# A cap made by a two-element scan in place of a three-operand vector instruction, inside a 256-step recurrence

## The chip, the cores and the metric

The kernel runs on the eight cores of one Trainium2 chip, one launch. Each core computes one of the eight sequences of the batch. The metric is the device time of the slowest core in microseconds. All arithmetic that matters here is in 32-bit floats. The engines are called PE (matrix), DVE (vector), ACT (scalar functions), POOL (general) and SP (issues DMAs).

## What is computed

The reference is a sandwich: half a six-layer local-attention network, then a memory recurrence, then the same half network again, each on the layer-normed activations. Only the middle part is touched:

```python
def _ln2(M):
    mu = jnp.mean(M, axis=(-2, -1), keepdims=True)
    var = jnp.mean((M - mu) ** 2, axis=(-2, -1), keepdims=True)
    return (M - mu) * jax.lax.rsqrt(var + EPS_LN)

def step(M, kv):
    k_t, v_t = kv
    v_pred = jnp.einsum('bf,bfd->bd', k_t, M)
    surprise = jnp.linalg.norm(v_t - v_pred, axis=-1, keepdims=True)
    delta = k_t[:, :, None] * v_t[:, None, :]
    M = M + eta_c[None, :, None] * surprise[:, :, None] * delta
    return (_ln2(M), None)
```

It runs over 256 tokens. The 64 x 128 memory `M` is never updated token by token in the kernel. The surprise and the variance of a step follow from a handful of scalars (inner products of keys, values and the memory), so the kernel carries these scalars through the 256 steps and folds the memory itself only once in 16 steps.

## The kernel before

**Stages.** The first network runs from 0 to 284 us, the preparation of the recurrence to 303 us, the recurrence (the scan stage) to 584 us, the second network to the end. Every engine's instructions stand in a fixed, hand-written order, and engines meet on counting semaphores. There is no scheduler.

**One step of the recurrence.** Each quantity stands once per partition, the same on all 128 partitions. Step t does the following.

- DVE, `scan_dve`: waits for `scan_ready` and makes the row of results, `res` (line 557), ten numbers, by a scan over 10 elements (each element is the one before times a factor, plus a term).
- DVE: brings the answers of the following tokens up to date, `fac` (a three-operand instruction issued through the helper on line 529, its operand lies in PSUM). In some of the 16 positions of a chunk it then does an extra piece of the fold: `e_scaled`, `m`, `fac` (L546), or the reciprocal `f`.
- ACT, `scan_act`: waits for `scanned` and takes the square root of one element of the row, `root` (line 662).
- DVE: waits for `root_done` and makes `cap`, the minimum of (an element of the row times the root) and another element of the row. It is one instruction on one element per partition, with a three-operand form whose middle operand, the root, is read from memory as a scalar of each partition:

```python
stt(g.cap[:, :], now[:, TWICE_P:TWICE_P + 1], g.root[:, t % 4:t % 4 + 1], now[:, X_AT:X_AT + 1], ALU.mult, ALU.min)
```

- ACT: waits for `capped` and makes the square root of (element minus cap), written to twenty places of `w_rows` (line 669). It signals `scan_ready`.
- DVE, right behind `cap`: `carry` (line 518) waits for `coef_full`, multiplies 4 elements into a PSUM bank `bank_o`, and `polynomials` (line 525) runs a scan over 40 elements into `poly`. It signals `scan_ready` too. The row of the next step needs both signals.

**The coefficients.** `coef_full` comes from PE. When the `fac` instruction of step t is done, POOL (line 754) multiplies products into row t + 2 of `terms`, and PE (line 641, two passes, a matrix of ones as the second operand) sums them into `bank_o` for step t + 2. The carry that is issued in step t + 1 needs this. So the way by POOL and PE has somewhat more than one step of time.

**What else PE does.** In positions 0, 8, 10, 12 and 14 of a chunk of 16 steps, PE runs a piece of the next answers (line 607, two passes, 92 to 174 columns) directly behind the line-641 product of that position and ahead of the next one. In positions 2, 4 and 6 it runs a small product of the fold (lines 619, 624, 628). In position 14 POOL rescales the row by a second instruction (line 760) before it signals PE, since the units change at the border of the chunk.

Of the kernel before, what the change touches and what calls it, by code (L numbers as in the profile page):

```python
# [8 lines left out]
ACT = mybir.ActivationFunctionType  # L9
# [5 lines left out]
CORES, SEQ, DIM = 8, 256, 128  # L15
# [86 lines left out]
def build(nc, xT, w_qkv, w_o, w_1, w_2, smalls, scales, mem_w, consts, out, stacks=STACKS):  # L102
    ctx = ExitStack()
    with ctx:
        def sb(name, shape, dt=F32):
            return ctx.enter_context(nc.sbuf_tensor(name, shape, dt))
# [75 lines left out]
        STEPS = 16  # L182
        NCH = SEQ // STEPS
# [5 lines left out]

        RESULTS, SLOTS = 10, 4  # L190
        ROW = RESULTS * SLOTS
        U_AT, TAU_AT, X_AT, TWICE_P = 2, 3, 7, 9

        T_S, T_R, T_XS, T_X1, T_X0, T_2VZ, T_P = 3, 5, 19, 21, 24, 35, 37
        BY_CARRY, BORDER, PRODUCTS = 11, 16, 6
# [3 lines left out]
        def mid_buffers():  # L199
            alloc = ExitStack()  # L200

            def sb(name, shape):
                return alloc.enter_context(nc.sbuf_tensor(name, shape, F32))
            return dict(
                fac=sb("fac", [128, PAIRS_HELD, FACTORS]), w_rows=sb("w_rows", [128, 2 * STEPS + 1, ROW]), carry=sb("carry", [128, SEQ + 1, 2, 2]),
                terms=sb("terms", [128, SEQ + 2, ROW]),
                yn=sb("yn", [128, SEQ]), msq=sb("msq", [128, SEQ]), mlog=sb("mlog", [128, SEQ]), mrs=sb("mrs", [128, 2, SEQ]),
                neg=sb("neg", [64, 2, SEQ]), qT=sb("qT", [64, SEQ]), vT=sb("vT", [128, SEQ]), mem_T=sb("mem_T", [128, SEQ]),
                ke=sb("ke", [64, PAIRS_HELD, 2]), e32=sb("e32", [64, NCH, ROWS]), va=sb("va", [128, NCH, ROWS]),
                kk=sb("kk", [64, SEQ]), ee=sb("ee", [64, SEQ]), vsq=sb("vsq", [128, SEQ]), ones=sb("ones", [128, 128]),  # L210
                na=sb("na", [128, SEQ]), t1=sb("t1", [128, SEQ]), t2=sb("t2", [128, SEQ]), t3=sb("t3", [128, SEQ]), t4=sb("t4", [128, SEQ]),  z1=sb("z1", [128, SEQ]), z2=sb("z2", [128, SEQ]), ze2=sb("ze2", [128, SEQ]), kk2=sb("kk2", [64, SEQ]), ee2=sb("ee2", [64, SEQ]),
                e_rows=sb("e_rows", [128, NCH // TILE_CHUNKS, MEM]), va_rows=sb("va_rows", [128, NCH // TILE_CHUNKS, DIM]),
                gram=sb("gram", [128, NCH // TILE_CHUNKS, 2 * ROWS]), 
                masked=sb("masked", [128, 2, STEPS, 2 * ROWS]), e_scaled=sb("e_scaled", [128, MEM]),
                vv=sb("vv", [128, SEQ]), poly=sb("poly", [128, 2, ROW]), res=sb("res", [128, 4, RESULTS]),
                root=sb("root", [128, 4]), cap=sb("cap", [128, 1]), wc=sb("wc", [128, 2, STEPS]),
                f=sb("f", [128, 2]), f2=sb("f2", [128, 2]), m=sb("m", [64, DIM]),
            ), alloc

# [2 lines left out]
        g = type("Buffers", (), buffers)  # L222
# [5 lines left out]
        root_done = sem("root_done")  # L228

        scanned, scan_ready, carry_done, capped, bulk_done = (  # L230
            sem("scanned"), sem("scan_ready"), sem("carry_done"), sem("capped"), sem("bulk_done"))
# [42 lines left out]

            return 2 * (2 * HALF_WINDOWS * (s + 1) - (s + 1) // HALVES)

        CLEARS, HELD_ZEROS, ZEROS, STARTS_POOL = 10, 11, 16, 2

        def places(*names):

# [246 lines left out]
        def scan_dve(dve):  # L527
            def stt(out, in0, scalar, in1, op0, op1):
                return dve.scalar_tensor_tensor(out=out, in0=in0, scalar=scalar, in1=in1, op0=op0, op1=op1)  # L529

            def fold(c):

                n = rows_of(c - 1)[1]

                def scale_rows():
                    dve.wait_ge(wt_full, c)
                    dve.tensor_tensor(g.e_scaled[:, :], g.e_rows[:, n, :], bank_t[:, 0:MEM], ALU.mult).then_inc(er_done, 1)

                def add_memory():
                    dve.wait_ge(mp_full, c)  # L540
                    stt(g.m[:, :], g.m[:, :], g.f[0:MEM, (c - 1) % 2:(c - 1) % 2 + 1], bank_m[0:MEM, 0:DIM], ALU.mult, ALU.add).then_inc(m_done, 1)

                def add_answers():
                    dve.wait_ge(yi_full, c)
                    new = g.fac[:, STEPS * (c + 1):STEPS * (c + 2), ANSWERS:ANSWERS + 2]
                    dve.tensor_tensor(new, new, bank_t[:, 0:ROWS].rearrange("p (t k) -> p t k", k=2), ALU.add).then_inc(yi_added, 1)  # L546

                return scale_rows, add_memory, add_answers

            for t in range(1, SEQ + 1):  # L550
                i, c, o = t - 1, t // STEPS, t % STEPS
                now, before = g.res[:, t % 4, :], i // STEPS
                rescale = o == 0 and t < SEQ
                w_row = g.w_rows[:, i % (2 * STEPS), :]

                dve.wait_ge(scan_ready, 2 * t)
                dve.tensor_tensor_scan(now, w_row[:, 0:RESULTS], g.poly[:, t % 2, SLOTS - 1:ROW:SLOTS], 0.0, ALU.mult, ALU.add).then_inc(scanned, 1)  # L557
                if t == SEQ:
                    break
                if rescale:  # L560

                    w_row = g.w_rows[:, 2 * STEPS, :]
                    dve.wait_ge(wf_done, c)
                    dve.wait_ge(yscaled, c)

                if i % (STEPS // 2) == 0:
                    dve.wait_ge(z_full, 2 * i // STEPS + 1)
                wait(dve, bulk_done, min(t - 1, SEQ - 2))
                if c >= 1 and o == FOLD_AT[2] + 1:
                    dve.wait_ge(yi_added, c)  # L570
                at = t + 1 - STEPS * before
                end = min(STEPS * (before + 2), SEQ + 1)
                if t + 2 < end:
                    rest = g.fac[:, t + 2:end, ANSWERS:ANSWERS + 2]
                    stt(rest, changes(i)[:, at + 1:at + 1 + end - t - 2, :], w_row[:, 1:2], rest, ALU.mult, ALU.add).then_inc(bulk_done, 1)
                if c >= 1 and o in FOLD_AT:
                    if o == FOLD_AT[2]:
                        dve.wait_ge(bulk_done, t)
                    fold(c)[FOLD_AT.index(o)]()
                if o == FACTOR_AT and c + 1 < NCH:  # L580

                    dve.reciprocal(g.f[:, c % 2:c % 2 + 1], g.root[:, (t - 1) % 4:(t - 1) % 4 + 1]).then_inc(f_done, 1)
                dve.wait_ge(root_done, t)
                stt(g.cap[:, :], now[:, TWICE_P:TWICE_P + 1], g.root[:, t % 4:t % 4 + 1], now[:, X_AT:X_AT + 1], ALU.mult, ALU.min).then_inc(capped, 1)
                carry(dve, t + 1)
                polynomials(dve, t + 1, w_row)
            dve.wait_ge(root_done, SEQ)
            dve.reciprocal(g.f[:, (NCH - 1) % 2:(NCH - 1) % 2 + 1], g.root[:, SEQ % 4:SEQ % 4 + 1]).then_inc(f_done, 1)
            dve.wait_ge(f_done, NCH)
            scale_rows, add_memory, _ = fold(NCH)  # L590
            scale_rows()
            add_memory()
# [63 lines left out]
        def scan_act(act):  # L656
            act.wait_ge(md_dve, STARTS)
            for t in range(SEQ + 1):
                now, c = g.res[:, t % 4, :], t // STEPS
                if t:  # L660
                    act.wait_ge(scanned, t)
                    act.activation(g.root[:, t % 4:t % 4 + 1], now[:, TAU_AT:TAU_AT + 1], ACT.Sqrt).then_inc(root_done, 1)  # L662
                if t == SEQ:
                    break
                wait(act, capped, t)
                if t % STEPS == 0:

                    wait(act, wc_done, c - 1)
                act.activation(g.w_rows[:, t % (2 * STEPS), :].rearrange("p (a b) -> p a b", b=SLOTS)[:, :, 1:3],  # L669
                               g.cap[:, 0:1].unsqueeze(2).to_broadcast([128, RESULTS, 2]), ACT.Sqrt, bias=now[:, X_AT:X_AT + 1], scale=-1.0)\  # L670
                    .then_inc(scan_ready, 1)

        def zero_held(pool):
# [9 lines left out]
        def scan_pool(pool):  # L683
            pool.wait_ge(x_ready, 2 * STREAMS)
            for buffer, value in ((g.ones[:, :], 1.0), (g.ke[:, :, :], 0.0), (g.kk[:, 0:1], 0.0), (g.kk2[:, 0:2], 0.0), (g.ze2[:, 0:1], 0.0),
                                  (g.e32[:, :, STEPS:], 1.0), (g.res[:, :, :], 0.0), (g.m[:, :], 0.0), (g.cap[:, :], 0.0)):
                pool.memset(buffer, value).then_inc(cleared, 1)
            pool.wait_ge(cleared, CLEARS - 1)
            pool.memset(g.res[:, 0, TAU_AT:TAU_AT + 1], 1.0).then_inc(cleared, 1)
            for buffer in (g.terms[:, 0:4, :], g.terms[:, SEQ:, :], g.terms[:, 4:SEQ, 0:ROW:8], g.terms[:, 4:SEQ, 4:ROW:8],  # L690
                           g.terms[:, 4:SEQ, 11:30:2]):
                pool.memset(buffer, 0.0).then_inc(zeroed, 1)
# [52 lines left out]
            for t in range(1, SEQ - 1):  # L745
                c, o = t // STEPS, t % STEPS
# [747 lines left out]
```

## Time and profile before

| | us |
|---|---|
| median of 3 runs (866.83 to 868.06) | 867.43 |
| profiled execution, its own time | 865.41 |
| its span, first to last instruction on the slowest core (core 3) | 863.6 |
| spans of the eight cores | 855.6 to 863.6 |
| scan stage, first to last `res` on core 3 | 303.2 to 583.6 |

The profile is one execution, taken on the slowest core. Between its span and its own time lie 1.8 us, and it was 2.0 us under the median of the runs. The scan stage is identical on all cores in kind and nearly in length, so a change in it moves every core.

Busy time is given per engine. PE stands for the matrix engine's multiplications, PEld for its weight loads, which overlap them. The granted clock of PE is a share of 2.4 GHz. In the rows, `x2` behind a matrix instruction means two passes that are shown as one line, with the time from the start of the first to the end of the last.

### The profile page before, as it was taken

The page shows a single profiled execution, that of the slowest core. Times are in us where ns is not written, and L with a number is a line of the kernel's source. Part 1 is how long each engine was busy: PE and PEld are TensorE (multiplying, and loading weights), DVE is VectorE, ACT ScalarE, POOL GpSimd, SP SyncE. Part 2 cuts the span into 40 slices and gives each one's busy share as a digit, 9 for nine tenths or more (in the row PEclk, how much of TensorE's full clock was granted, in tenths as well). Part 3 has the DMA queues.
Part 4 walks back from the last instruction along what each step waited for, and adds up shares of the span by engine and source line. Part 5 has one row for each costly group of instructions (what it writes and reads, how often), then busy time and mean ns, then how long its engine had stood idle before and what let it go on. Part 6 is the DMA issues. An engine that isn't in the chain of part 4 may idle for free.

```text
span 863.6 us, 24703 instructions; the slowest of 8 cores (855.6 to 863.6 us)
## 1 busy us (share of the span) xinstructions
PE 747.1 (87%) x9221; PEld 524.8 (61%) x9221; DVE 664.9 (77%) x2330; ACT 498.7 (58%) x1222; POOL 341.2 (40%) x613
## 2 busy tenths in 40 slices
PE   4799999799999778888888888877899999998997
PEld 1466666566667456666666666653466666666666
DVE  3688888778874678888888888884688888788884
ACT  2476767567775644444444444443466767776774
POOL 1454545344445633233233222221454545444440
PEclk9799999999999955555555555556799999999999
DMA  8414262616262000000000000000426252625230
GB/s 261 109 48 134 54 175 53 171 46 178 52 180 66 1 0 2 0 1 0 2 1 0 1 0 2 1 1 9 129 52 180 51 178 51 182 54 178 52 97 8
DMA packets 41856, 59.60 MB, mean 69 GB/s; under 512 B 8588, under 2 KB 27016, under 8 KB 40200
## 3 DMA queue, kind: packets, MB, share of 16 engines
q1 hardware_dynamic: 41736, 58.01, 23.6%
q8 instruction: 73, 1.20, 0.6%
q14 instruction: 47, 0.39, 0.1%
HBM read 34.26 MB, written 0.13 MB: 40 GB/s over the span
## 4 chain that ended last, share of the span: by engine, by line
DVE 34%; issue 29%; POOL 17%; PE 12%; ACT 7%; DMA 1%; POOLq 0%; DVEq 0%; SPq 0%
POOL turned L1421 6%; POOL diff L1415 6%; DVE poly L525 6%; PE bank_o L641 4%; DVE res L557 4%; DVE cap L529 4%; DVE prod L1256 3%; DVE ssq L1268 3%; DVE prod L1260 3%; ACT root L662 3%; DVE bank_o L518 2%; POOL turned L1427 2%; DVE o L1304 2%; DVE ssq L1272 2%; DVE fac L529 2%
## 5 line engine op out<-in xcount | busy, mean ns | idle before, releaser
L641 PE MATMUL bank_o<-terms,ones 128*128 128x40 f32 x512 | 165.4, 425 | 38.2 <-POOL terms L754 30.2
L641 PEld LDWEIGHTS bank_o<-terms,ones 128*128 128x128 f32 x512 | 128.1, 311 | 89.8 <-POOL terms L754 68.1
L906 PE MATMUL bank_p<-wqkv,xs 128*128 128x512 f32 x288 | 152.4, 641 | 16.6 <-DVE prod L1260 8.3
L1421 POOL TENSOR_TENSOR turned<-prod 128x512 f32<-128x512 f32 x96 | 120.1, 1272 | 92.4 <-DVE prod L1260 92.4
L754 POOL TENSOR_TENSOR terms<-fac 128x20 f32<-128x20 f32 x254 | 55.7, 219 | 182.3 <-DVE fac L529 181.1
L669 ACT ACTIVATE w_rows<-cap,res 128x20 f32<-128x20 f32 x256 | 80.0, 312 | 76.4 <-DVE cap L529 75.1
L662 ACT ACTIVATE root<-res 128x1 f32<-128x1 f32 x256 | 51.9, 203 | 76.5 <-DVE res L557 76.5
L1415 POOL TENSOR_TENSOR diff<-diff,rnorm 128x512 f32<-128x512 f32 x48 | 50.0, 1043 | 114.6 <-DVE diff L1288 114.6
L906 PEld LDWEIGHTS bank_p<-wqkv,xs 128*128 128x128 f32 x288 | 48.3, 194 | 73.8 <-DVE prod L1260 36.0
L1427 POOL TENSOR_TENSOR turned<-turned,rnorm 128x512 f32<-128x512 f32 x48 | 50.0, 1042 | 77.9 <-ACT rnorm L1117 77.6
L1109 ACT ACTIVATE sq<-bank_p 128x512 f32<-128x512 f32 x96 | 57.4, 597 | 36.0 <-PE bank_p L906 20.7
L1256 DVE TENSOR_TENSOR prod<-bank_p,rots 128x512 f32<-128x512 f32 x96 | 65.7, 684 | 7.4 <-ACT sq L1109 6.7
L921 PE MATMUL bank_p<-const,turned 128*128 128x128 f32 x384 | 60.0, 281 | 12.8 <-DVE prod L1260 7.5
L529 DVE SCALAR_TENSOR_TENSOR cap<-res,root 128x1 f32<-128x1 f32 x255 | 55.7, 218 | 19.2 <-ACT root L662 0.3
L525 DVE TENSOR_TENSOR_SCAN poly<-w_rows,bank_o 128x40 f32<-128x40 f32 x256 | 60.4, 236 | 8.8
L1260 DVE TENSOR_TENSOR prod<-bank_p,rots 128x512 f32<-128x512 f32 x96 | 65.2, 679 | 0.0
L1268 DVE TENSOR_REDUCE ssq<-sq 128x8 f32<-128x512 f32 x96 | 60.8, 674 | 0.0
L921 PEld LDWEIGHTS bank_p<-const,turned 128*128 128x128 f32 x384 | 44.6, 143 | 20.3 <-DVE prod L1260 14.4
L557 DVE TENSOR_TENSOR_SCAN res<-w_rows,poly 128x10 f32<-128x10 f32 x256 | 45.6, 178 | 8.9
L968 PEld LDWEIGHTS bank_o<-v,probT 64*32 64x32 f32 x3072 | 34.1, 105 | 27.1 <-issue 27.0
L1102 ACT ACTIVATE v_rows<-bank_p 128x512 f32<-128x512 f32 x48 | 28.6, 595 | 35.6 <-PE bank_p L906 35.6
L1279 DVE TENSOR_REDUCE smax<-bank_s 128x4 f32<-128x256 f32 x96 | 36.2, 419 | 16.0 <-PE bank_s L938 14.5
(223 smaller groups left out, 1432.2 us busy)
## 6 DMA issues: line engine op xcount, KB each, us to landing
v<-v_rows SPq DMA_DIRECT2D x360, 64.0 KB, 2.0
wqkv<-in_w_qkv SPq DMA_DIRECT2D x12, 1536.0 KB, 10.4
wo<-in_w_o SPq DMA_DIRECT2D x12, 512.0 KB, 5.8
w<-in_w SPq DMA_DIRECT2D x12, 341.0 KB
scale_in<-in_scales SPq DMA_DIRECT2D x12, 128.0 KB, 5.2
w<-in_w SPq DMA_DIRECT2D x12, 128.0 KB
const<-in_consts SPq DMA_DIRECT2D x1, 706.0 KB, 5.6
w<-in_w SPq DMA_DIRECT2D x12, 42.5 KB
```

The lines of the kernel that those rows point to most:

```text
L525: dve.tensor_tensor_scan(g.poly[:, t % 2, :], w_row, bank_o[t % 2][:, 0:ROW], 0.0, ALU.mult, ALU.add).then_inc(scan_ready, 1)
L529: return dve.scalar_tensor_tensor(out=out, in0=in0, scalar=scalar, in1=in1, op0=op0, op1=op1)
L557: dve.tensor_tensor_scan(now, w_row[:, 0:RESULTS], g.poly[:, t % 2, SLOTS - 1:ROW:SLOTS], 0.0, ALU.mult, ALU.add).then_inc(scanned, 1)
L641: pe.matmul(bank_o[t % 2][:, 0:ROW], g.ones[:, :], g.terms[:, t, :], start=True, stop=True).then_inc(coef_full, 1)
L669: act.activation(g.w_rows[:, t % (2 * STEPS), :].rearrange("p (a b) -> p a b", b=SLOTS)[:, :, 1:3], g.cap[:, 0:1].unsqueeze(2).to_broadcas ...
L906: pe.matmul(bank_p[i % 2][:, :], xs[:, HALF * j:HALF * j + HALF], wqkv[:, p, at:at + GROUP], start=True, stop=True).then_inc(proj_full, 1)
L921: last = pe.transpose(bank_p[n % 2][:, 128 * c:128 * c + 128], turned[:, n, 128 * c:128 * c + 128], ident)
L1256: dve.tensor_tensor(prod[:, n % 2, 0, :].rearrange("p (h d) -> p h d", d=HEAD_DIM), bank, c_table, ALU.mult).then_inc(prod_done, 1)
L1260: dve.tensor_tensor(prod[:, n % 2, 1, :].rearrange("p (h r d) -> p h r d", h=GROUP_HEADS, r=2), swapped, s_table, ALU.mult)\
L1268: dve.tensor_reduce(ssq[:, u, kind, :], sq[:, n % 2, :].rearrange("p (h d) -> p h d", d=HEAD_DIM), AX.X, ALU.add).then_inc(ssq_done, 1)
L1415: pool.tensor_tensor(d, d, rnorm[:, s % 2, u, 0, :].unsqueeze(2).to_broadcast([128, GROUP_HEADS, 64]), ALU.mult).then_inc(scaled_done, 1)
L1421: pool.tensor_tensor(turned[:, n, :], prod[:, n % 2, 0, :], prod[:, n % 2, 1, :], ALU.add).then_inc(turned_done, 1)
```

## The change

The row `res` gets two more places in front: place 0 holds a constant 1.0 and place 1 the root. ACT writes the square root there and no longer into the tile `root`, which goes. The ten results move to places 2 to 11. `cap` gets two elements instead of one, and DVE makes it by a scan over two elements that starts from 3e38. The first operand is places 0 and 11 of the row (one, and twice p), the second is places 1 and 9 (the root, and x). Element 0 is min(3e38 * 1, root), which is the root. Element 1 is min(root * twice p, x), which is the cap. ACT reads element 1. The reciprocals read the root from the row.

```diff
-        U_AT, TAU_AT, X_AT, TWICE_P = 2, 3, 7, 9
+        ONE_AT, ROOT_AT, RESULT_AT = 0, 1, 2
+        U_AT, TAU_AT, X_AT, TWICE_P = RESULT_AT + 2, RESULT_AT + 3, RESULT_AT + 7, RESULT_AT + 9
+        HUGE = 3e38
...
-                dve.tensor_tensor_scan(now, w_row[:, 0:RESULTS], g.poly[:, t % 2, SLOTS - 1:ROW:SLOTS], 0.0, ALU.mult, ALU.add).then_inc(scanned, 1)
+                dve.tensor_tensor_scan(now[:, RESULT_AT:], w_row[:, 0:RESULTS], g.poly[:, t % 2, SLOTS - 1:ROW:SLOTS], 0.0, ALU.mult, ALU.add).then_inc(scanned, 1)
...
                 dve.wait_ge(root_done, t)
-                stt(g.cap[:, :], now[:, TWICE_P:TWICE_P + 1], g.root[:, t % 4:t % 4 + 1], now[:, X_AT:X_AT + 1], ALU.mult, ALU.min).then_inc(capped, 1)
+                dve.tensor_tensor_scan(g.cap[:, :], now[:, ONE_AT:TWICE_P + 1:TWICE_P - ONE_AT], now[:, ROOT_AT:X_AT + 1:X_AT - ROOT_AT], HUGE,
+                                       ALU.mult, ALU.min).then_inc(capped, 1)
                 carry(dve, t + 1)
...
-                    act.activation(g.root[:, t % 4:t % 4 + 1], now[:, TAU_AT:TAU_AT + 1], ACT.Sqrt).then_inc(root_done, 1)
+                    act.activation(now[:, ROOT_AT:ROOT_AT + 1], now[:, TAU_AT:TAU_AT + 1], ACT.Sqrt).then_inc(root_done, 1)
...
-                               g.cap[:, 0:1].unsqueeze(2).to_broadcast([128, RESULTS, 2]), ACT.Sqrt, bias=now[:, X_AT:X_AT + 1], scale=-1.0)\
+                               g.cap[:, 1:2].unsqueeze(2).to_broadcast([128, RESULTS, 2]), ACT.Sqrt, bias=now[:, X_AT:X_AT + 1], scale=-1.0)\
...
-            pool.wait_ge(cleared, CLEARS - 1)
+            pool.wait_ge(cleared, CLEARS - 2)
             pool.memset(g.res[:, 0, TAU_AT:TAU_AT + 1], 1.0).then_inc(cleared, 1)
+            pool.memset(g.res[:, :, ONE_AT], 1.0).then_inc(cleared, 1)
```

The order of the instructions on every engine is the same in both kernels, place by place, except for the one added memset on POOL. It stands before the recurrence.

## Rows read from the trace of the kernel before

**Rows 1.** The chain of work that ended last, from the page: shares by line.

```profile
POOL turned L1421 6%; POOL diff L1415 6%; DVE poly L525 6%; PE bank_o L641 4%; DVE res L557 4%; DVE cap L529 4%; DVE prod L1256 3%; DVE ssq L1268 3%; DVE prod L1260 3%; ACT root L662 3%; DVE bank_o L518 2%; POOL turned L1427 2%; DVE o L1304 2%; DVE ssq L1272 2%; DVE fac L529 2%
```

**Rows 2.** Busy time by stretch, the scan stage: start:end, length, engines, granted clock, DMA.

```profile
303.20:583.60 280.40, 241.30 (x754) 180.39 (x754) 235.11 (x1334) 131.41 (x510) 83.06 (x369) 0.50 0.00 1
```

**Rows 3.** DVE groups by form, whole span: busy, mean ns of one, idle before.

```profile
L529 DVE SCALAR_TENSOR_TENSOR cap<-res,root 128x1 f32<-128x1 f32 x255 | 55.7, 218 | 19.2 <-ACT root L662 0.3
L557 DVE TENSOR_TENSOR_SCAN res<-w_rows,poly 128x10 f32<-128x10 f32 x256 | 45.6, 178 | 8.9
...
L582 DVE RECIPROCAL f<-root 128x1 f32<-128x1 f32 x15 | 2.3, 150 | 0.0
```

**Rows 4.** Timeline of position 12, DVE and ACT: start us, length us, instruction.

```profile
421.46 0.18 DVE L557 TENSOR_TENSOR_SCAN res<-w_rows,poly 128x10 f32<-128x10 f32 x1
421.56 0.24 DVE L529 SCALAR_TENSOR_TENSOR fac<-bank_p,w_rows,fac 128x36 f32<-128x36 f32 x1
421.68 0.20 ACT L662 ACTIVATE root<-res 128x1 f32<-128x1 f32 x1 [0.25 <-DVE res L557]
...
421.91 0.22 DVE L529 SCALAR_TENSOR_TENSOR cap<-res,root 128x1 f32<-128x1 f32 x1
422.05 0.17 DVE L518 TENSOR_TENSOR bank_o<-res,carry 128x4 f32<-128x4 f32 x1
...
422.16 0.31 ACT L669 ACTIVATE w_rows<-cap,res 128x20 f32<-128x20 f32 x1 [0.29 <-DVE cap L529]
422.25 0.24 DVE L525 TENSOR_TENSOR_SCAN poly<-w_rows,bank_o 128x40 f32<-128x40 f32 x1
422.52 0.18 DVE L557 TENSOR_TENSOR_SCAN res<-w_rows,poly 128x10 f32<-128x10 f32 x1
```

**Rows 5.** The form with the most columns of the second scan, whole span.

```profile
L525 DVE TENSOR_TENSOR_SCAN poly<-w_rows,bank_o 128x40 f32<-128x40 f32 x256 | 60.4, 236 | 8.8
```

**Rows 6.** Timeline of PE, positions 8 to 16 of the same chunk.

```profile
416.23 0.82 PE L607 MATMUL bank_p<-masked,va_rows 32*128 32x136 f32 x2
416.98 0.65 PE L641 MATMUL bank_o<-terms,ones 128*128 128x40 f32 x2
...
418.37 0.94 PE L607 MATMUL bank_s<-masked,va_rows 32*128 32x174 f32 x2
419.25 1.30 PE L641 MATMUL bank_o<-terms,ones 128*128 128x40 f32 x4
420.48 0.88 PE L607 MATMUL bank_s<-masked,va_rows 32*128 32x156 f32 x2
421.29 0.65 PE L641 MATMUL bank_o<-terms,ones 128*128 128x40 f32 x2
422.16 0.65 PE L641 MATMUL bank_o<-terms,ones 128*128 128x40 f32 x2 [0.22 <-POOL terms L754]
422.74 0.73 PE L607 MATMUL bank_s<-masked,va_rows 32*128 32x92 f32 x2
423.40 0.65 PE L641 MATMUL bank_o<-terms,ones 128*128 128x40 f32 x2
...
425.14 0.92 PE L607 MATMUL bank_s<-masked,va_rows 32*128 32x168 f32 x2
425.99 1.28 PE L641 MATMUL bank_o<-terms,ones 128*128 128x40 f32 x4
```

**Rows 7.** Timeline of the carry of position 10, which follows a PE product.

```profile
419.93 0.17 DVE L518 TENSOR_TENSOR bank_o<-res,carry 128x4 f32<-128x4 f32 x1
```

**Rows 8.** Timeline of POOL at position 14, its two instructions.

```profile
423.99 0.22 POOL L754 TENSOR_TENSOR terms<-fac 128x20 f32<-128x20 f32 x1 [0.83 <-DVE fac L529]
...
424.29 0.23 POOL L760 TENSOR_TENSOR terms<-terms,f 128x24 f32<-128x24 f32 x1
```

**Rows 9.** Who waited for whom, scan stage: us in total, times, longest.

```profile
DVE bank_o L518 <- PE bank_o L641: 5.0, 15, 0.9
```

More of the change, by code:

```diff
@@ L214, in mid_buffers @@
                 masked=sb("masked", [128, 2, STEPS, 2 * ROWS]), e_scaled=sb("e_scaled", [128, MEM]),
-                vv=sb("vv", [128, SEQ]), poly=sb("poly", [128, 2, ROW]), res=sb("res", [128, 4, RESULTS]),
-                root=sb("root", [128, 4]), cap=sb("cap", [128, 1]), wc=sb("wc", [128, 2, STEPS]),
+                vv=sb("vv", [128, SEQ]), poly=sb("poly", [128, 2, ROW]), res=sb("res", [128, 4, RESULT_AT + RESULTS]),
+                cap=sb("cap", [128, 2]), wc=sb("wc", [128, 2, STEPS]),
                 f=sb("f", [128, 2]), f2=sb("f2", [128, 2]), m=sb("m", [64, DIM]),
@@ L275, in v_copies @@
             return 2 * (2 * HALF_WINDOWS * (s + 1) - (s + 1) // HALVES)
-        CLEARS, HELD_ZEROS, ZEROS, STARTS_POOL = 10, 11, 16, 2
+        CLEARS, HELD_ZEROS, ZEROS, STARTS_POOL = 11, 11, 16, 2
         def places(*names):
@@ L580, in scan_dve @@
                 if o == FACTOR_AT and c + 1 < NCH:
-                    dve.reciprocal(g.f[:, c % 2:c % 2 + 1], g.root[:, (t - 1) % 4:(t - 1) % 4 + 1]).then_inc(f_done, 1)
+                    dve.reciprocal(g.f[:, c % 2:c % 2 + 1], g.res[:, (t - 1) % 4, ROOT_AT:ROOT_AT + 1]).then_inc(f_done, 1)
                 dve.wait_ge(root_done, t)
-                stt(g.cap[:, :], now[:, TWICE_P:TWICE_P + 1], g.root[:, t % 4:t % 4 + 1], now[:, X_AT:X_AT + 1], ALU.mult, ALU.min).then_inc(capped, 1)
+                dve.tensor_tensor_scan(g.cap[:, :], now[:, ONE_AT:TWICE_P + 1:TWICE_P - ONE_AT], now[:, ROOT_AT:X_AT + 1:X_AT - ROOT_AT], HUGE,
+                                       ALU.mult, ALU.min).then_inc(capped, 1)
                 carry(dve, t + 1)
@@ L587, in scan_dve @@
             dve.wait_ge(root_done, SEQ)
-            dve.reciprocal(g.f[:, (NCH - 1) % 2:(NCH - 1) % 2 + 1], g.root[:, SEQ % 4:SEQ % 4 + 1]).then_inc(f_done, 1)
+            dve.reciprocal(g.f[:, (NCH - 1) % 2:(NCH - 1) % 2 + 1], g.res[:, SEQ % 4, ROOT_AT:ROOT_AT + 1]).then_inc(f_done, 1)
             dve.wait_ge(f_done, NCH)
```

## Prediction, made before the changed kernel ran

> **What bounds the kernel now.** I read the chain of work that ended last first [rows 1]. No single engine fills it. Lines 525, 641, 557, 529 (cap), 662 and 518 are all lines of the recurrence, and they share its 280.4 us. I then read the busy time of that stage alone [rows 2]. DVE is busy 235.1 us of 280.4, PE 241.3, and PE's granted clock is 0.50, that is 1.2 GHz. Two engines at 84% and 86% in a stage of short instructions that wait for each other mean a loop of latencies with a second loop close behind it. DMA is idle there.
>
> The timeline of one plain step shows the first loop [rows 4]. The row of results starts at 421.46. ACT's root starts 0.22 later, cap at 421.91 (0.45 after the row), the carry at 422.05 (0.14 after cap), the 40-element scan at 422.25, and the next row at 422.52. The period is P = 1.06 us. From cap on there are two arms. One is cap (0.218), ACT's `w_rows` from 422.16 to 422.47, then the row: ready at about 422.50. The other is the carry and the 40-element scan, ready at 422.49. The arms end within 0.01 to 0.02 us of each other, and both hang on cap. ACT's arm hangs on its end, the DVE arm on when DVE takes the next instruction. So cap's length is on the path by either arm, which is the reader's main point here.
>
> **What the swap gives in one step.** Two rows give the scan's length by its elements: 178 ns for 10 [rows 3] and 236 ns for 40 [rows 5], (236 - 178) / 30 = 1.93 ns an element. For two elements that is 178 - 8 x 1.93 = 162.5 ns. Cap takes 218 ns today [rows 3], so it ends s = 0.056 us earlier. The bounds: the scan can't well be longer than the 10-element one (178 ns, s = 0.040), and nothing small on DVE in these rows is under the reciprocal's 150 ns (s = 0.068). I take 162.5, since it is an extension of the same instruction by 8 elements.
>
> Does the DVE arm shorten as well? DVE takes the next instruction about 0.08 us before the last one's end, whichever kind it is: `fac` starts 0.10 after the start of the 0.178 us scan, the carry 0.14 after the start of the 0.218 us cap [rows 4]. So behind a 0.162 us scan the carry starts at 0.08, again 0.056 earlier. Both arms shorten by the same s and the period of a plain step falls to 1.00 us. Over 255 caps the swap alone is worth 255 x 0.056 = 14.3 us.
>
> A rule of the Trainium skill speaks against this. Vector Engine (DVE) Microarchitecture Reference, section 5.2 (rate slope and fixed cost), gives all built-in one- and two-source operations, and programs of several micro-operations, the same fixed cost of about 75 ns after overlap; by this alone the carry's start behind cap would not move and the sum would be nothing. The trace has 0.10 between starts behind the ten-element scan but 0.14 behind the one-element cap, so it agrees for the scan and not for the three-operand form.
>
> **What the second loop takes back.** Shorter steps leave less time for POOL and PE. From the row of position u - 2 to the line-641 product of position u it takes 0.70 (421.46 to 422.16), then 0.58 to the line-607 piece (422.16 to 422.74), then x until the next line-641 product starts, 0.65 for its two passes, and 0.03 to the carry. In total 1.96 + x [rows 4, 6]. x is read between starts [rows 6]: 0.75 at position 8, 0.88 at 10, 0.81 at 12, 0.66 at 14, 0.85 at the border. At the border POOL's second instruction adds 0.30 (423.99 to 424.29) [rows 8], so 1.15 in effect. DVE comes to the same carry after 2P + 0.45 + 0.14 = 2.71 us, plus any wait of the piece before, w. Hence the carry waits x - 0.75 - w, if that is positive. The check: at position 10 this gives 0.13, and indeed the product that starts at 419.25 ends at 419.90 and the carry starts at 419.93 [rows 6, 7].
>
> Before, the waits of a chunk are 0 at position 8 (where a fold instruction in step 6 also adds 0.04 on DVE), 0.13 at 10, none at 12 and 14, and 1.15 - 0.75 = 0.40 at the border: 0.53 us. The view of waits books 15 of them, one a chunk, to PE [rows 9]; the waits at position 10 aren't booked there, since PE's own row shows no gap, so that view is a lower bound.
>
> After, DVE comes 3s = 0.17 earlier: twice by the period, once by the carry's own place in its step. The waits are then 0.75 - 0.75 - 0.04 + 0.17 = 0.13 at 8, 0.88 - 0.75 + 0.17 - 0.13 = 0.17 at 10, 0.06 at 12, 0.02 at 14 and 1.15 - 0.75 + 0.17 - 0.02 = 0.55 at the border, together 0.93 us. The fold's small products in positions 2, 4 and 6 are shorter than any piece, and DVE's own fold instructions give them time, so I count no wait there. The give-back is 0.93 - 0.53 = 0.40 us a chunk, and 15 x 0.40 = 6.0 us.
>
> **The sum** is 14.3 - 6.0 = 8.3 us less. With a 178 ns scan (3s = 0.12) the waits are 0.08, 0.17, 0.01, 0.02 and 0.50, 0.25 more than before, and the sum is 255 x 0.040 - 15 x 0.25 = 10.2 - 3.8 = 6.4 us. With 150 ns (3s = 0.20) they are 0.16, 0.17, 0.09, 0.02 and 0.58, 0.49 more, and the sum is 17.3 - 7.4 = 9.9 us.
>
> **Edits that cost nothing.** ACT's root writes one element as before, 0.20 us, only to another address. The reciprocals (15 of 150 ns) read another address. `w_rows` reads element 1 of the cap. The constant 1.0 is one more small memset on POOL before the recurrence, with the clears that are done long before the first row; if that cover were gone it would cost one memset, under 0.2 us once. No wait is added and none moves. On every engine the order is the same, so nothing is queued behind anything new.
>
> **From the profile to the time.** The profiled execution took 865.41 us, 863.6 of span and 1.8 around it, and the sum makes it 857.1. The median of the runs is 2.0 us higher, 867.4, and I predict that: 867.4 - 8.3 = 859.1 us.
>
> **Rivals.**
>
> *The whole gain arrives.* Ends of PE's passes are modelled in a profile. If its products are ready earlier than their rows say, the second loop doesn't bite and the time is 867.4 - 14.3 = 853.1 us. Against it: the carry at 419.93 starts 0.03 us behind a modelled end, at the place where the formula says that it must wait [rows 7]. It also would need a PE that is not held to half its clock, and the whole stage is at 0.50 while PE is 86% busy [rows 2].
>
> *No change.* The fixed cost is one and the same for all of DVE's small instructions once they follow each other, and the 218 ns of cap belong to its place (behind a wait for ACT, reading what has just been written), not to its three-operand form. A scan in the same place would then take 218 ns too: 867.4 us. For it: cap is the one instruction here whose three inputs are all new. Against it: the ten-element scan also stands behind a wait for ACT, reads what has just been written, and takes 178. The page named above states a rule of this kind.
>
> *Slower.* The scan in this place costs more than the three-operand form. Its first result is fed back as a factor of the second, its operands are strided, and its second operation is a minimum, while every scan in the rows adds. The point from which this decides is 218 ns. If it took as long as the 40-element scan, 236 ns, each step would grow by 0.018 us, 4.6 us in all, of which the waits for PE (0.53 us a chunk) would take up about a third. That gives 867.4 + 3 = 870.4 us. For it there is only that no row shows this form. Against it: the 10-element scan reads with a stride of four and feeds back ten times. Shorter steps by themselves can't make the kernel slower, as each engine's order is fixed and every start is the latest of its conditions.
>
> **How the numbers follow.** The forecast with its give-back, scan of 150 to 178 ns: 0.80. The whole gain: 0.07. No change or nearly: 0.07. Slower: 0.06. The forecast's own range is 857.5 to 861.0. The give-back is a chain of small differences of rows that are rounded to 0.01 us, and five of them a chunk over 15 chunks can be off by 2 us or so. The range is therefore 855.0 to 863.5; it leaves out the whole gain and the cases without gain, 0.2 together. What this kernel's measurement can tell from no change is about 0.2%, 1.7 us. So faster has 0.80 + 0.07 = 0.87, within 0.2% has 0.07, slower has 0.06.
>
> **What would show it.** Cap's row should read about 162 ns, the carry should start 0.08 behind it, and a plain step such as position 12 should have a period of 1.00. The waits of DVE for PE should be more than before: new ones at position 8 (0.13) and a longer one at the border (0.55 against 0.40). The stage should be 280.4 - 8.3 = 272.1 us long, with PE's clock still at 0.50 and the same length of both networks. The prediction is wrong in its first step if cap is outside 150 to 178 ns, in its second if the carry doesn't follow it at length minus 0.08, and in its third if the stage shrinks by less than 6.4 or by more than 9.9 us with cap at 162.

## The result, and the profile after

| | before | after |
|---|---|---|
| median, us | 867.43 | 864.53 (863.07 to 865.39, 5 runs) |
| span of the profiled execution | 863.6 | 861.7 |
| scan stage, first to last `res` | 303.2 to 583.6: 280.4 | 303.2 to 580.7: 277.5 |

In some executions the cores of one die show a lower granted clock and take longer; the medians and ratios here leave these out, so experiment 1 reads 859.13 us where a later expectation has 860.3.

The ratio is 0.9964 with a 95% interval of 0.9947 to 0.9981. The change is faster by 2.9 us, and the scan stage is shorter by as much (280.4 - 277.5 = 2.9). This holds on each core: the stage takes 280.4 to 280.6 us on the eight cores before, 277.4 to 277.8 after. The rest of the span differs by 8 us between the cores of one execution, so the stage is the sharper measure of the two. Forecast were 8.3 us less and 859.1 us, so the time lies above the range.

The first view is the list of groups by form of the changed kernel, on DVE. The columns are those of [rows 3].

```profile
L586 DVE TENSOR_TENSOR_SCAN cap<-res 128x2 f32<-128x2 f32 x255 | 51.0, 200 | 18.9 <-ACT res L665 0.3
L559 DVE TENSOR_TENSOR_SCAN res<-w_rows,poly 128x10 f32<-128x10 f32 x256 | 45.6, 178 | 8.9
...
L584 DVE RECIPROCAL f<-res 128x1 f32<-128x1 f32 x15 | 2.3, 151 | 0.0
```

Cap's mean is 200 ns where 162 was forecast, and this two-element scan is longer than the ten-element one. A mean like that calls for a look at the spread. The answer for the tile `cap` has, behind the count, least, median and greatest duration in ns. First the kernel before, then after.

```profile
L529 DVE SCALAR_TENSOR_TENSOR cap<-res,root x255: 202/219/229, 303.7 to 583.0; 128x1 f32<-128x1 f32 x128
```

```profile
L586 DVE TENSOR_TENSOR_SCAN cap<-res x255: 143/210/231, 303.6 to 580.2; 128x2 f32<-128x2 f32 x128
```

The old form is nearly constant. The new one runs from 143 to 231 ns. The same instruction takes 0.16 us or less in some steps and 0.20 to 0.23 in most. The timeline of positions 2, 3 and 12 of one chunk of the changed kernel shows what goes with it.

```profile
410.13 0.25 POOL L758 TENSOR_TENSOR terms<-fac 128x20 f32<-128x20 f32 x1 [0.77 <-DVE fac L531]
410.14 0.16 DVE L586 TENSOR_TENSOR_SCAN cap<-res 128x2 f32<-128x2 f32 x1
410.22 0.20 DVE L520 TENSOR_TENSOR bank_o<-res,carry 128x4 f32<-128x4 f32 x1
...
411.16 0.22 POOL L758 TENSOR_TENSOR terms<-fac 128x20 f32<-128x20 f32 x1 [0.77 <-DVE fac L531]
411.17 0.23 DVE L586 TENSOR_TENSOR_SCAN cap<-res 128x2 f32<-128x2 f32 x1
...
420.37 0.18 DVE L559 TENSOR_TENSOR_SCAN res<-w_rows,poly 128x10 f32<-128x10 f32 x1
...
420.79 0.22 POOL L758 TENSOR_TENSOR terms<-fac 128x20 f32<-128x20 f32 x1 [0.39 <-DVE fac L531]
420.82 0.21 DVE L586 TENSOR_TENSOR_SCAN cap<-res 128x2 f32<-128x2 f32 x1
420.95 0.16 DVE L520 TENSOR_TENSOR bank_o<-res,carry 128x4 f32<-128x4 f32 x1
...
421.41 0.18 DVE L559 TENSOR_TENSOR_SCAN res<-w_rows,poly 128x10 f32<-128x10 f32 x1
```

POOL's product starts up to 0.035 us ahead of cap in most plain steps. In the position 2 shown, cap takes 0.16 and the product 0.25, and the carry behind the short cap takes 0.20 instead of 0.16. In position 3 the product takes its usual 0.22 and cap 0.23, and cap ends at 411.40, just behind the product's end at 411.38. In position 12 it is 421.03 behind 421.01. In 188 steps of the stage cap ends 0.011 to 0.019 us behind the product's end, whatever its own length comes to. These rows suggest that one of the two engines is held until the other is done; experiment 1 tests it. The period at position 12 is 1.04 us, where 1.00 was forecast and 1.06 was before [rows 4]. The busy time of the stage and the wait of DVE for PE, in the two views of [rows 2] and [rows 9]:

```profile
303.18:580.70 277.52, 241.30 (x754) 180.39 (x754) 231.78 (x1334) 131.37 (x510) 83.65 (x369) 0.50 0.00 1
```

```profile
DVE bank_o L520 <- PE bank_o L644: 6.0, 16, 1.0
```

PE's clock is unchanged at 0.50, and the wait for PE has grown by 1.0 us only (5.0 before). The second loop did not take the gain. It hardly had a gain to take: the 255 caps are together 55.7 - 51.0 = 4.7 us shorter, where 14.3 were forecast.

From the start times of all steps I worked out the mean period by position. Against before, position 4 gained 0.055 us, position 6 0.035, position 1 0.031, positions 2 and 10 to 14 0.012 to 0.018 each, and the others 0.008 or less. Position 8 lost 0.031 and position 15, at the border, 0.013. This makes 0.18 us a chunk, and 16 x 0.18 = 2.9 us. Positions 4 and 6 are those in which a fold instruction puts cap later, by when only 0.13 and 0.16 us of POOL's product are left.

### The profile page after: what moved, and what is told of

Same layout as the page of the kernel before. It is cut to its first block, busy times and chain, and to the rows that moved or that the text cites. A ratio compares the mean times of both kernels' runs of the same rounds, so it can differ in the third digit from the quotient of the medians.

```text
span 861.7 us, 24704 instructions; the slowest of 8 cores (856.3 to 861.7 us)
## 1 busy us (share of the span) xinstructions
PE 744.4 (86%) x9221; PEld 523.0 (61%) x9221; DVE 660.8 (77%) x2330; ACT 498.4 (58%) x1222; POOL 341.9 (40%) x614
## 4 chain that ended last, share of the span: by engine, by line
DVE 34%; issue 29%; POOL 16%; PE 13%; ACT 7%; DMA 1%; POOLq 0%; DVEq 0%; SPq 0%
POOL diff L1419 6%; DVE poly L527 6%; POOL turned L1425 5%; PE bank_o L644 4%; DVE res L559 4%; DVE cap L586 3%; DVE prod L1260 3%; DVE ssq L1272 3%; DVE prod L1264 3%; ACT res L665 3%; DVE bank_o L520 2%; POOL turned L1431 2%; DVE ssq L1276 2%; DVE o L1308 2%; DVE fac L531 2%
## 5 line engine op out<-in xcount | busy, mean ns | idle before, releaser
L665 ACT ACTIVATE res<-res 128x1 f32<-128x1 f32 x256 | 51.9, 203 | 78.5 <-DVE res L559 78.5
L586 DVE TENSOR_TENSOR_SCAN cap<-res 128x2 f32<-128x2 f32 x255 | 51.0, 200 | 18.9 <-ACT res L665 0.3
L520 DVE TENSOR_TENSOR bank_o<-res,carry 128x4 f32<-128x4 f32 x256 | 41.8, 163 | 9.1 <-PE bank_o L644 8.3
```

The source lines that it names most:

```text
L665: act.activation(now[:, ROOT_AT:ROOT_AT + 1], now[:, TAU_AT:TAU_AT + 1], ACT.Sqrt).then_inc(root_done, 1)
```

## The experiments

**Theory A**: cap as a scan takes 0.15 to 0.16 us by itself, but cap and POOL's product exclude each other, so where the product starts first, cap ends no sooner than the product. **Theory B**: 0.21 us is cap's own length in this place, and POOL has no part. **Theory C**: the step is bound by the way over POOL and PE, whatever cap's length.

**1. POOL's product after cap.** In eight positions POOL waits for ACT's root too, which puts its product just behind the start of cap. Nothing else changes.

```diff
                 pool.wait_ge(bulk_done, t)
+                if o in (1, 2, 3, 5, 7, 9, 11, 13):
+                    pool.wait_ge(root_done, t)
```

> The changed kernel, in which POOL also waits for the root of the step before its product, in positions 1, 2, 3, 5, 7, 9, 11 and 13 of each chunk, so that cap starts before POOL's product there. Theory A (cap and POOL's product exclude each other: whichever starts first holds the other up to its end): in these positions cap reads 0.15 to 0.16 us where it read 0.21 to 0.22, POOL's product grows to about 0.25, a plain step falls from 1.05 to about 1.00, and the time is about 4 us below the changed kernel, near 860. Theory B (the 0.21 us are cap's own, behind a wait for ACT and on data just written, and POOL has no part in it): cap stays at 0.21 and the time is that of the changed kernel, 864.5, or up to 2 us more for the later product. Theory C (cap's length gives little since the way by POOL and PE has no slack): cap shortens, but every step waits for PE instead, and the time is 864.5 or more.

Measured: 859.13 us beside 868.16 for the kernel before, ratio 0.9901 (0.9871 to 0.9931), stage from 302.0 to 576.5 = 274.5 us. The timeline at positions 7 and 8 of one chunk, 7 with the wait and 8 without it:

```profile
412.94 0.16 DVE L586 TENSOR_TENSOR_SCAN cap<-res 128x2 f32<-128x2 f32 x1
413.02 0.16 DVE L520 TENSOR_TENSOR bank_o<-res,carry 128x4 f32<-128x4 f32 x1
413.05 0.22 POOL L760 TENSOR_TENSOR terms<-fac 128x20 f32<-128x20 f32 x1 [0.96 <-ACT res L665]
...
413.92 0.22 POOL L760 TENSOR_TENSOR terms<-fac 128x20 f32<-128x20 f32 x1 [0.65 <-DVE fac L531]
413.93 0.22 DVE L586 TENSOR_TENSOR_SCAN cap<-res 128x2 f32<-128x2 f32 x1
```

Cap reads 0.16 with the product 0.11 behind it and 0.22 with the product 0.01 ahead of it, in neighbouring steps. The carry starts 0.08 behind the short cap. The mean period of the positions with the wait is 0.99 to 1.00 us, in position 2 it is 1.02. So theory B falls here: cap's place, its wait for ACT and its freshly written data are the same in both rows. The product's own 0.25, which the expectation had, was not seen with a start 0.11 us behind cap's. It is seen in the changed kernel, where the two start closer. There, in positions 1 to 3, the product leads by a few thousandths of a microsecond: in all 19 steps with a lead of 0.001 to 0.004 us cap is short and the product takes about 0.25, in all steps with 0.006 or more cap is held, and at 0.005 both occur.

The wait has a price at position 4, whose carry now waits 0.10 us for PE. Even so, adding a wait made the stage 3.0 us shorter (277.5 - 274.5).

**2. The same wait in the kernel before.**

```diff
                 pool.wait_ge(bulk_done, t)
+                if o in (1, 2, 3, 5, 7, 9, 11, 13):
+                    pool.wait_ge(root_done, t)
```

> The kernel before with the same wait on POOL in the same positions. Theory A: its three-operand cap takes about 0.20 us where nothing disturbs it (position 4) and 0.22 beside POOL, so at most 0.02 us a step in half of the steps is to be had: 867.4 or 1 to 2 us less. Theory B: no change in cap, 867.4 or up to 2 us more. If this run gained as much as the other one, the collision would be no reason for the small gain of the scan.

Measured: 872.07 us beside 868.16, ratio 1.0049 (1.0031 to 1.0067), stage from 302.9 to 589.1 = 286.2 us. The expectation missed: it is slower by 4 us, and theory A had it equal or faster. The timeline at position 11:

```profile
422.85 0.22 DVE L529 SCALAR_TENSOR_TENSOR cap<-res,root 128x1 f32<-128x1 f32 x1
422.96 0.22 POOL L756 TENSOR_TENSOR terms<-fac 128x20 f32<-128x20 f32 x1 [1.07 <-ACT root L662]
422.99 0.22 DVE L518 TENSOR_TENSOR bank_o<-res,carry 128x4 f32<-128x4 f32 x1
...
423.24 0.24 DVE L525 TENSOR_TENSOR_SCAN poly<-w_rows,bank_o 128x40 f32<-128x40 f32 x1
```

Cap has the same 0.22 us with POOL out of its way, not the 0.20 that I had taken from position 4 for its undisturbed length. So beside POOL the old form lost next to nothing: in positions 1 to 3, where it lost most, its mean was 0.225 to 0.228. The carry is now the one that is held: 0.22 instead of 0.16, since the product starts 0.03 ahead of it. It too reads two tensors from SBUF. In the changed kernel with the wait the carry comes 0.06 sooner, ahead of the product, and goes free. The same wait is worth -3.0 us of stage in one kernel and 286.2 - 280.4 = +5.8 in the other, by the order of two starts.

**3 and 4. POOL reads nothing.** POOL's product is replaced by a memset of the same places, once in the changed kernel and once in the kernel before. The products are then missing from the result.

```diff
-                made = pool.tensor_tensor(places, ...
+                made = pool.memset(places, 0.0)
```

> The changed kernel with POOL's product of each step replaced by a memset of the same places: POOL reads nothing, and the products are left out of the result. Theory A: cap reads 0.14 to 0.16 us in all 255 steps, whatever POOL's timing. Theory B: cap keeps its 0.21 us in most steps. The way by POOL and PE is also shorter by what the memset is shorter than 0.22, so the waits for PE shrink, and the time is 7 to 12 us under the changed kernel by theory A, 0 to 4 by theory B.

> The kernel before with the same memset in place of POOL's product (the products are left out of the result). Theory A: the three-operand cap reads 0.20 us in all steps, and the difference between this run and the same edit on the changed kernel is what the scan is worth when nothing is in its way: 255 x 0.05 to 0.06, some 11 to 14 us less what waits for PE take back. Theory B: the difference is the 2.9 us that the two kernels have.

Measured: 858.82 us (ratio 0.9898, 0.9855 to 0.9940) on the changed kernel, 868.28 us (1.0009, 0.9988 to 1.0030) on the one before. The stages are 271.7 (302.4 to 574.1) and 282.2 us (301.7 to 583.9). Position 7 of the changed kernel so edited:

```profile
413.26 0.12 POOL L758 MEMSET terms<- 128x20 f32 x1 [0.91 <-DVE fac L531]
413.30 0.16 DVE L586 TENSOR_TENSOR_SCAN cap<-res 128x2 f32<-128x2 f32 x1
413.38 0.17 DVE L520 TENSOR_TENSOR bank_o<-res,carry 128x4 f32<-128x4 f32 x1
```

The memset starts before cap and overlaps it in 219 of 255 steps, and cap has 0.16 or less in all of these. The only long caps left are 15 of 0.22 us in position 15, beside another POOL instruction that reads. With POOL's product gone cap is short in its old place, which theory B excludes. The runs do not tell whether it is the missing reads or the shorter instruction that frees cap. The memset ends 0.07 us or more before cap does, and in position 4 of the changed kernel even 0.13 us that are left of the real product don't show in cap's length.

With the memset on both sides the swap is worth 282.2 - 271.7 = 10.5 us of stage, against 2.9 with the product. This is not what the real kernel would gain without the hold, as the memset also makes the way over POOL 0.10 us shorter than the product does. The changed kernel gained less than the 7 to 12 us that theory A expected against 864.5, and the stage of the kernel before grew by 1.8 us. In both a reason lies in the steps in which POOL also makes a piece of `masked`, which it now starts 0.13 us earlier. First such a step of the kernel before with the memset, then one of the changed kernel with the memset:

```profile
378.50 0.12 POOL L754 MEMSET terms<- 128x20 f32 x1 [1.00 <-DVE fac L529]
378.54 0.45 DVE L529 SCALAR_TENSOR_TENSOR cap<-res,root 128x1 f32<-128x1 f32 x1
378.57 0.40 POOL L697 TENSOR_TENSOR masked<-gram,own 128x128 f32<-128x128 f32 x1
378.91 0.16 DVE L518 TENSOR_TENSOR bank_o<-res,carry 128x4 f32<-128x4 f32 x1
```

```profile
378.68 0.16 DVE L586 TENSOR_TENSOR_SCAN cap<-res 128x2 f32<-128x2 f32 x1
378.71 0.40 POOL L701 TENSOR_TENSOR masked<-gram,own 128x128 f32<-128x128 f32 x1
378.75 0.38 DVE L520 TENSOR_TENSOR bank_o<-res,carry 128x4 f32<-128x4 f32 x1
```

A longer POOL instruction holds for longer. One of 0.40 us holds the three-operand cap for 0.45, until 378.99, just behind its own end at 378.97. There are 24 such caps. In the changed kernel the scan, which also starts 0.03 us ahead of POOL, is not held, and the carry behind it is: 0.38 us in place of 0.16, until 379.13 behind 379.11, in 23 steps. So the three-operand form loses a start that the scan wins. With POOL 0.11 behind (experiment 2) it wins too. That it claims the reading later than the scan is the plain way to read this; no run tests it further.

**5. POOL's product with one operand.**

```diff
-                made = pool.tensor_tensor(places, ...
+                made = pool.tensor_scalar(places, g.fac[:, t + 2, :].rearrange("p (i h e) -> p i h e", i=5, h=2), 0.0, None, ALU.mult)
```

> The changed kernel with POOL's two-operand product replaced by a one-operand product with zero (the products are left out of the result). If POOL holds cap because it reads SBUF at all, cap keeps 0.21 where POOL starts first and ends just behind POOL's end. If it is POOL's second operand that matters, cap reads 0.16 in all positions, as with the memset.

```profile
414.08 0.26 POOL L758 TENSOR_SCALAR terms<-fac 128x20 f32<-128x20 f32 x1 [0.88 <-DVE fac L531]
414.09 0.21 DVE L586 TENSOR_TENSOR_SCAN cap<-res 128x2 f32<-128x2 f32 x1
```

Cap is still held, though for less: 146/193/223 ns (least, median, greatest), mostly 0.19 to 0.21 where POOL starts 0.006 us or more ahead. POOL's own instruction is longer here, 261 ns, and cap ends before it (414.09 + 0.21 = 414.30 against 414.08 + 0.26 = 414.34), so the hold ends before POOL's row does, by 0.05 us. One operand on POOL's side is enough to hold cap; that cap ends behind POOL's end did not come true. There are two executions only, too few for a verdict on the time.

**6. Cap with one tensor operand.**

```diff
-                dve.tensor_tensor_scan(g.cap[:, :], now[:, ONE_AT:TWICE_P + 1:TWICE_P - ONE_AT], now[:, ROOT_AT:X_AT + 1:X_AT - ROOT_AT], HUGE,
-                                       ALU.mult, ALU.min).then_inc(capped, 1)
+                dve.tensor_scalar(g.cap[:, 1:2], now[:, TWICE_P:TWICE_P + 1], now[:, ROOT_AT:ROOT_AT + 1], now[:, X_AT:X_AT + 1],
+                                  ALU.mult, ALU.min).then_inc(capped, 1)
```

> The changed kernel with cap made by one instruction that has a single tensor operand (twice p) and takes root and x as two scalars of each partition, product then minimum. Theory A1 (what excludes POOL is a second tensor operand in SBUF): this form isn't held by POOL, cap has one length in all positions, and it is the length of an operand-from-memory form, about 0.20 as the undisturbed three-operand cap; then the time is about 867, as before, or 866 if it is a little shorter. Theory A2 (any reading of SBUF by POOL holds any instruction of DVE): cap reads 0.22 beside POOL and 0.20 elsewhere. If two scalars cost no more than none (0.15), the time falls to 859 to 861.

Measured: 878.98 us, ratio 1.0116 (1.0078 to 1.0153), 11 us more than before. The tile `cap`:

```profile
L586 DVE TENSOR_SCALAR cap<-res x255: 258/273/275, 305.0 to 596.9; 128x1 f32<-128x1 f32 x128
```

The length hardly varies whatever POOL does, but this does not decide between A1 and A2. At 0.27 us cap outlasts POOL's product by 0.06 us or more in every step where they overlap, and a hold up to the product's end would not show. The three-operand cap was nearly as constant before, and was held all the same where POOL's instruction was longer (experiment 4). The length itself is 0.07 us above the 0.20 expected. With the other two forms this makes a row. In a plain step, with nothing in the way, cap has 0.16 with no scalar read from memory, 0.22 with one, and 0.27 with two. That is 0.05 to 0.06 us more for each scalar that is read per partition, and it would be what the scan saves. The three are different operations, though, so that the scalars are the cause is argued and not shown. Nor are the 11 us the price of the longer cap alone: the carry behind it is held beside `masked`, for 0.39 to 0.40 us, in 18 steps.

**7. Another set of positions, and all of them.**

```diff
                 pool.wait_ge(bulk_done, t)
+                if o % 2 and o < STEPS - 1:
+                    pool.wait_ge(root_done, t)
```

> The changed kernel with POOL waiting for the root in positions 1, 3, 5, 7, 9, 11 and 13 (without 2). By the exclusion of cap and POOL's product: cap 0.16 in the odd positions below 15, 0.21 in 2, 8, 10, 12 and 14. Position 2 loses some 0.03, and POOL's earlier product of position 2 gives position 3 a little; the time is that of the run with 2 included, 860.3, within 1 us. A second version near 860 would show that the gain isn't an accident of one set of positions.

Measured: 860.99 us, ratio 0.9910 (0.9878 to 0.9942), stage 273.4 us. The ratio does not differ from that of the first set. The stage is 1.1 us shorter, and is so on each core (273.3 to 273.6 us against 274.5 to 274.8). Position 2 has the longer cap again, and the carry of position 4 no longer waits for PE.

With the line `pool.wait_ge(root_done, t)` in every position:

> The changed kernel with POOL waiting for the root in every position. By the exclusion, cap reads 0.16 everywhere but the later product (by about 0.13) now reaches the carries that wait for PE: positions 8, 10, 12, 14 and the border wait up to 0.13 longer. If the second loop (POOL and PE) is as tight as the prediction's formula says, the gain over the changed kernel shrinks: 861 to 864. If that loop had slack, this run would be the fastest of all, 857 to 859.

Measured: 867.98 us, ratio 0.9996 (0.9974 to 1.0017), stage 280.5 us. It missed upwards: cap is short in all steps and the whole gain is gone. Here theory C is right. The tile `cap`, the view of waits, and a part of the timeline with cap and carry of position 8:

```profile
L586 DVE TENSOR_TENSOR_SCAN cap<-res x255: 144/161/164, 305.7 to 585.3; 128x2 f32<-128x2 f32 x128
```

```profile
DVE bank_o L520 <- PE bank_o L644: 15.6, 61, 1.0
```

```profile
418.96 1.32 PE L644 MATMUL bank_o<-terms,ones 128*128 128x40 f32 x4
...
419.25 0.16 DVE L586 TENSOR_TENSOR_SCAN cap<-res 128x2 f32<-128x2 f32 x1
...
419.65 0.17 DVE L520 TENSOR_TENSOR bank_o<-res,carry 128x4 f32<-128x4 f32 x1 [0.23 <-PE bank_o L644]
```

The product starts 0.13 us later than in the changed kernel, and what waits for PE comes later by as much: the carry is 0.40 behind cap here, 0.08 if it were free. By the means over all chunks, the carries of positions 4, 8, 10, 12 and of the border wait 0.11, 0.30, 0.14, 0.23 and 0.67 us, together 1.45 us a chunk. The kernel before waited 0.53, so 0.92 are new, and the shorter cap brings back 16 x 0.06 = 0.96. So nothing is left.

**8. The comparison on one chip.** The changed kernel and the version of experiment 1 once more, side by side.

> The changed kernel itself, to be compared on one chip with the version in which POOL waits for the root in positions 1, 2, 3, 5, 7, 9, 11 and 13. Ratio to the kernel before 0.995 to 0.998, a stage of about 277.5 us.

> POOL waits for the root in positions 1, 2, 3, 5, 7, 9, 11 and 13. If the exclusion of cap and product is what took the gain of the scan, the ratio to the kernel before is 0.989 to 0.993 and the stage about 274.5 us, 3 us below the changed kernel of the same call; if the first result was chance, it is within 1 us of the changed kernel.

Measured: 865.4 us, ratio 0.9942 (0.9908 to 0.9975), stage 278.0 us, for the changed kernel; 862.35 us, 0.9900 (0.9853 to 0.9947), stage 274.7 us, for the version with the wait. The intervals of these two ratios overlap; those of the first measurements (0.9947 to 0.9981 and 0.9871 to 0.9931) do not, but they were not taken side by side. The stages decide it: 277.5 to 278.0 us on the eight cores without the wait, 274.5 to 274.8 with it, as the first time. The version with the wait beats both kernels.

## Why the prediction was wrong

- **Sign.** Faster was right; 2.9 us came where 8.3 were forecast.
- **The swap's length.** The step that failed is "s = 0.056 us earlier" taken in every one of 255 steps, 14.3 us in the sum, where the caps came out 4.7 us shorter. The length itself was right: 162.5 ns forecast, 161 ns median where nothing holds cap (the run with the wait in all positions). But in 179 of 255 steps of the changed kernel cap took 0.20 us or more, in 164 of them held by POOL's product and in 15 beside another POOL instruction that reads, in position 15. The statement behind it, "No wait is added and none moves", holds for semaphores only, and so does the one that every start is the latest of its conditions. The rows of before hardly show the hold, as the old cap, 0.22 by itself, was finished no sooner than the product anyway. What the rows did show, and I left out, is that the two instructions overlapped in time. The plain step was written down with POOL's row missing. It stood at 421.88 to 422.10, beside cap from 421.91 to 422.13 [rows 4]:

```profile
421.88 0.22 POOL L754 TENSOR_TENSOR terms<-fac 128x20 f32<-128x20 f32 x1 [0.39 <-DVE fac L529]
```

- **A page that had it.** The Trainium skill, SBUF — State Buffer, section "Who interferes with whom", says that a DVE instruction with two SBUF inputs contends with a GpSimd instruction that reads SBUF and not with one that only writes, and that whichever is issued first keeps the other out. The runs agree with the first half: cap has 0.20 to 0.23 us beside the product and 0.16 behind none. The 0.16 beside the memset fit the half on writing, but no run here shows it, since the memset was too short to tell. On the order the runs agree but for starts that are close: the three-operand cap lost to a POOL instruction that started 0.03 us later, and the scan won against one that started 0.004 us earlier.
- **Both arms, and the next instruction.** The carry starts 0.08 us behind a short cap, as forecast, and the plain steps of experiment 1 with a short cap have a period of 0.99 to 1.00 us. In position 1 of the changed kernel the short cap gives 1.03 us only: POOL's product has just started, and the carry is held in cap's place (0.20 us instead of 0.16).
- **The second loop.** Little of it came into play in the changed kernel. Where caps are short it does. In experiment 1 the carry starts later than the place 0.08 us behind cap by 0.14, 0.17 and 0.07 us at positions 8, 10 and 12 and 0.52 at the border, against 0.13, 0.17, 0.06 and 0.55 in the prediction. The formula fits there. At 8, 10 and 12 a part of this is the hold of cap, which is still in place.
- **The rival "no change"** was the nearest, and had half of the reason: the length did belong to cap's place. The cause it named, the wait for ACT and new data, is refuted by neighbouring rows of experiment 1.
- **The doubt about the fixed cost.** One fixed cost for all forms is not what these rows show: cap has 0.16, 0.22 and 0.27 us in the three forms, and the carry starts 0.08, 0.14 and 0.19 us behind it.
- **The sum.** The expected 14.3 - 6.0 became 4.7 - 1.8 = 2.9. The hold took 9.6 us of the first term. Of the 1.8 us, 1.0 are the longer wait for PE in the view of waits, and the rest is about what the held carries behind short caps cost (21 steps, 0.04 us each). With the product moved aside in eight positions the gain over the kernel before is 5.9 us of stage.

## What to carry to other kernels

Before you shorten a small DVE instruction, put POOL's rows beside it. If the instruction reads two tensors from SBUF and POOL reads SBUF at the same time, its new end can be POOL's end, and the gain is only what is left over that. Where the two start within a few hundredths of a microsecond of each other, an added wait that lets the critical one go first can be worth more than the shorter instruction, but only in the steps whose later way has slack. Where the path is made of instructions of 0.2 us, try a form without scalars that are read per partition: here the two-element scan took 0.16 us where the three-operand form took 0.22.

## What the runs showed that I had not expected

- The minimum of a product and a value takes 0.16 us as a two-element scan, 0.22 in the form with one scalar read per partition and 0.27 in the form with two.
- A few thousandths of a microsecond between two starts decide which of the two engines is held (positions 2 and 3 of the changed kernel), for 0.05 to 0.07 us on DVE or 0.03 on POOL. Where DVE's cap wins, its carry is held for 0.04.
- The three-operand form is exposed to a POOL instruction that starts 0.03 us after it (0.45 us beside a 0.40 us instruction), and no more to one that starts 0.11 after it (0.22 us). The scan is not held by one that starts 0.03 us after it (0.16 us). Where between these its point lies was not tried.
- One and the same added wait made the scan stage of the changed kernel 3.0 us shorter and that of the kernel before 5.8 us longer.
- POOL's one-operand product of 0.26 us lets cap go 0.05 us before its own row ends, while the two-operand one holds it to the end.
